# Four sign buffers and eight tail staging buffers in a fused Mamba and ternary-FFN kernel, with the delta loads issued from ScalarE's queue

**Trace summary.** How to read it: one execution, slowest core, us unless ns; L and a number is a source line. 1 busy time by engine, 2 the same in 40 slices (tenths; PEclk the granted TensorE clock), 3 DMA queues, 4 the chain that set the end, 5 groups by cost and what they waited for, 6 DMA issues and landing times.

```text
span 5226.3 us, 66358 instructions; the slowest of 8 cores (5189.2 to 5226.3 us)
## 1 busy us (share of the span) xinstructions
PE 4400.1 (84%) x20957; PEld 1930.1 (37%) x21376; DVE 4290.3 (82%) x3053; ACT 3136.7 (60%) x3372; POOL 558.0 (11%) x943
## 2 busy tenths in 40 slices
PE   6877657888798899999999866789899899987796
PEld 3433223333343344444444322334344344432242
DVE  7866566788788799899999765889999999976683
ACT  5555555777778578578587444647657567433332
POOL 1100000000000100100100100010110110111111
PEclk9988878999999999999999988899999999998898
DMA  9877778888777767767777787864564554688788
GB/s 231 195 161 191 198 192 210 210 200 200 206 216 218 238 207 218 240 200 223 235 209 213 213 187 175 207 178 128 138 158 134 143 145 133 160 171 171 165 165 137
DMA packets 391607, 982.20 MB, mean 188 GB/s; under 512 B 54496, under 2 KB 120032, under 8 KB 382816
## 3 DMA queue, kind: packets, MB, share of 16 engines
q0 software_dynamic: 132000, 426.31, 38.5%
q1 hardware_dynamic: 259264, 551.63, 34.5%
HBM read 865.19 MB, written 234.75 MB: 210 GB/s over the span
## 4 chain that ended last, share of the span: by engine, by line
DMA 32%; PE 23%; DVE 13%; ACT 12%; SPq 11%; issue 9%; another core or an unknown queue 0%; ACTq 0%; DVEq 0%; POOLq 0%; POOL 0%
PE P L1065 21%; DMA dnf<-early 10%; DMA guf<-early 10%; DVE arena L1304 7%; DMA arena<-dxsp 4%; ACT dA L1599 3%; SPq L788 3%; DMA zsp<-mid 3%; SPq L724 3%; ACT early L1531 3%; DMA mid<-xrow 2%; ACT L1599 1%; DVE arena L1287 1%; SPq L783 1%; SPq L771 1%
## 5 line engine op out<-in xcount | busy, mean ns | idle before, releaser
L1065 PE MATMUL P<-big,ring 128*128 128x512 bf16 x17765 | 4111.7, 390 | 554.5 <-ACT mid L1545 208.0
L1065 PEld LDWEIGHTS P<-big,ring 128*128 128x128 fp8e4 (+1 forms) x18176 | 1796.5, 100 | 2829.5 <-issue 849.9
L1297 DVE TENSOR_TENSOR_SCAN arena<-dA,arena 128x2048 bf16<-128x2048 f32 x256 | 1131.9, 4421 | 283.1 <-ACT dA L1599 282.4
L1599 ACT ACTIVATE dA<-arena,a_sb 128x1023 f32<-128x1023 bf16 (+1 forms) x1024 | 1119.4, 1142 | 279.7 <-DMA arena<-dsp 162.3
L1304 DVE TENSOR_TENSOR_SCAN arena<-dA,carry,arena 128x1024 bf16<-128x1024 f32 x512 | 1176.0, 2342 | 48.5 <-ACT dA L1599 48.2
L1531 ACT ACTIVATE early<-early 128x1024 fp8e4<-128x1024 f32 x384 | 400.3, 1050 | 756.2 <-DMA dnf<-early 400.9
L1287 DVE TENSOR_TENSOR arena<-arena 128x2048 bf16<-128x2048 bf16 x512 | 624.5, 1220 | 144.1 <-DMA arena<-dxsp 124.9
L1321 DVE TENSOR_TENSOR arena<-arena 128x2048 bf16<-128x2048 bf16 x512 | 625.6, 1222 | 0.1
L1599 ACT ACT_TABLE_LOAD x287 | 368.2, 1283 | 113.5 <-DVE arena L1304 106.9
L1569 ACT ACTIVATE mid<-P 128x512 f32<-128x512 f32 (+1 forms) x192 | 139.7, 732 | 432.3 <-PE P L1065 357.5
L1262 DVE SCALAR_TENSOR_TENSOR mid<-mid,small 128x1024 f32<-128x1024 f32 x192 | 246.0, 1281 | 112.5 <-ACT mid L1498 67.1
(11 more groups left out here) (89 smaller groups left out, 1544.5 us busy)
## 6 DMA issues: line engine op xcount, KB each, us to landing
early<-wgu SPq DMA_DIRECT2D x256, 512.0 KB, 9.5
ring<-guf POOLq DMA_DIRECT2D x256, 512.0 KB, 6.8
ring<-win POOLq DMA_DIRECT2D x128, 512.0 KB, 8.8
arena<-dsp SPq DMA_DIRECT2D x256, 256.0 KB
arena<-dxsp SPq DMA_DIRECT2D x256, 256.0 KB
early<-wd SPq DMA_DIRECT2D x128, 512.0 KB, 10.2
ring<-dnf POOLq DMA_DIRECT2D x128, 512.0 KB, 7.4
guf<-early SPq DMA_DIRECT2D x256, 128.0 KB, 9.8
```

Source lines behind the costliest of these rows:

```text
L1065: mm = e.matmul(out, w[:, o + k * 128:o + (k + 1) * 128], rhs[k], start=(k == 0 and first), stop=(k == len(rhs) - 1 and last))
L1297: e.tensor_tensor_scan(xb_flat[:, g % NXB, :], dA[:, g % 2, :], xb_flat[:, g % NXB, :], 0.0, ALU.mult, ALU.add).then_inc(S["scan"], 1)
L1599: m = e.activation(dA[:, g % 2, a * HL + c0:(a + 1) * HL], drep[:, q, c0:HL], AF.Exp, scale=a_flat[:, col + a:col + a + 1])
```

**Old kernel.**

- time, median of 3 runs (lowest to highest): 5375.68 us (5215.66 to 5541.94)
- the profiled execution, its own time: 5227.88 us
- span of its slowest core (the 8 cores: 5189.2 to 5226.3): 5226.3 us
- PE busy: 4400.1 us, 84%
- DVE busy: 4290.3 us, 82%
- ACT busy: 3136.7 us, 60%
- DMA: 982.20 MB, mean 188 GB/s
- mean granted TensorE clock of the slowest core: 0.927
- share of the chain that ended last: DMA, PE, DVE, ACT, SyncE's queue: 32%, 23%, 13%, 12%, 11%

**Computes.**

```python
# x: (8, 2048, 2048); one batch element per core
xn = layernorm(x)
return x + mamba(xn) + ffn(xn)

def mamba(h):                       # D_INNER 4096, D_STATE 16
    x, z = split(in_proj_w @ h)     # 2 x 4096 rows
    x = silu(conv4(x) + conv_b)     # depthwise, causal, 4 taps
    dt, B, C = split(x_proj_w @ x)  # 128 + 16 + 16
    delta = softplus(dt_proj_w @ dt + dt_proj_b)
    for t in range(2048):           # the scan
        s = s * exp(delta[t] * A) + delta[t] * B[t] * x[t]
        y[t] = sum_over_state(s * C[t])
    return out_proj_w @ ((y + x * D) * silu(z))

def ffn(x):                         # hidden 8192
    xq = activation_quant(rms_norm(x))
    p = silu(xq @ sign(W_g).T) * (xq @ sign(W_u).T)
    return p @ sign(W_d).T
```

**Change tried.** Signs get four lanes instead of two: the two new input buffers lie where the second convolution buffer was, so the second half's x projection has one convolution buffer from here on (`xpre1`, `cacc1`). The first 17 signs keep two lanes. The loads run four pieces ahead. `load_quad` is cut in two: the half for delta is issued by ScalarE at the head of a slot, the half for delta*x stays with SyncE. The tail's evictions get eight staging buffers in memory that the scan has left. Ahead of the slots, delta is stored before the tables are loaded, and the row loads stand at the head of SyncE's slot; `silu_x` of the second half runs ahead of the other evictions; some buffers move, and one statistic (`extremes(15)`, `scale_chain(3)`) runs after the last convolution.

```diff
+SIGN_LANE = [n % 2 if n < EARLY_SIGNS else n % 4 for n in range(N_SIGN)]
+SIGN_BEFORE = [max((m for m in range(n) if SIGN_LANE[m] == SIGN_LANE[n]), default=None) for n in range(N_SIGN)]
...
+        xpre1 = view(mid, 0, 1040, F32)
+        cacc1 = view(mid, 1040, 1024, F32)
+        sgfx = view(mid, 2080, 2048, F32, 2)
...
+        stage_t = [dA[:, a, b * HL:(b + 1) * HL] for a in range(2) for b in range(2)]
+        stage_t += [arena[:, a * HL:(a + 1) * HL] for a in range(4)]
...
             def signs(pieces):
                 for n in pieces:
-                    if n + 2 < N_SIGN and n not in (FIRST_SIGNS - 2, FIRST_SIGNS - 1):
-                        load_sign(n + 2)
+                    if n + 4 < N_SIGN:
+                        load_sign(n + 4)
                     store_sign(n)
...
-            load_row_again(8)
             store_bc(0)
+            store_delta(0)
             e.wait_ge(S["bcst"], 32)
             e.wait_ge(S["mm"], NT)
             tables_b(0, 0)
+            store_dx(0)
             tables_c(0, 0)
-            store_delta(0)
-            store_dx(0)
             for q in range(4):
-                load_quad(0, q)
+                load_dx_quad(0, q)
+            load_row_again(8)
...
                 if n >= 4 and i + 1 < TILES:
-                    load_quad(i + 1, n - 4)
+                    load_dx_quad(i + 1, n - 4)
...
                 j = ITEMS[n][2]
                 m = KDI + j
                 if s == 0:
-                    e.wait_ge(S["conv"], 3 * (m - 1))
-                    e.wait_ge(S["xs"], m - 1)
-                if j == 0 and s == 0:
                     e.wait_ge(S["conv"], 3 * m)
                     e.wait_ge(S["xs"], m)
...
             def sign(n):
-                stored(e, s_sld, n)
-                if n >= 2:
-                    stored(e, s_sst, n - 2)
-                e.activation(sg8[:, n % 2, :], sgf[:, n % 2, :], AF.Sign, saturate=False).then_inc(S["sgn"], 1)
+                e.wait_ge(s_sld[SIGN_LANE[n]], 16 * SIGN_NTH[n])
+                if SIGN_BEFORE[n] is not None:
+                    sign_stored(e, SIGN_BEFORE[n])
+                e.activation(sign_out(n), sign_in(n), AF.Sign, saturate=False).then_inc(S["sgn"], 1)
...
+            def load_quad(i, q):
+                if i > 0:
+                    e.wait_ge(S["exp"], HS * (i - 1) + q + 5)
+                e.wait_ge(S["dst"], 16 * (i + 1))
+                e.dma_start(out=drep[:, q, :], in_=half(dsp, i)[32 * q:32 * q + 32, :].partition_broadcast(4)).then_inc(
+                    s_dl[q], 16)
...
             for g in range(G + 1):
                 i, n = g // HS, g % HS
+                if n >= 4 and i + 1 < TILES:
+                    load_quad(i + 1, n - 4)
                 if g in Q_SCALE:
                     scale_rows(Q_SCALE[g])
+                for k in at_slot(g - 2):
+                    if ITEMS[k][0] == "x":
+                        silu_x(KDI + ITEMS[k][2])
```

More of the change, by code:

```diff
@@ L383, in sign_pieces @@
     return range(signs_due(g - 1), signs_due(g))
+SIGN_LANE = [n % 2 if n < EARLY_SIGNS else n % 4 for n in range(N_SIGN)]
+SIGN_BEFORE = [max((m for m in range(n) if SIGN_LANE[m] == SIGN_LANE[n]), default=None) for n in range(N_SIGN)]
+SIGN_NTH = [SIGN_LANE[:n + 1].count(SIGN_LANE[n]) for n in range(N_SIGN)]
 PARTS = [("n", t) for t in range(8)] + [("q", t) for t in range(8)]
@@ L398 @@
 MM_AT = {t: t if t < 4 else t + 4 for t in range(8)}
-MM_AT |= {8 + t: (21, 24, 26, 27, 28, 29, 30, 31)[t] for t in range(8)}
-SCALE_CHAIN_AT = {3: 0, 11: 1, 28: 2, 31: 3}
+MM_AT |= {8 + t: (21, 24, 26, 27, 28, 29, 30, 32)[t] for t in range(8)}
+SCALE_CHAIN_AT = {3: 0, 11: 1, 28: 2, 32: 3}
 NORM_CHAIN_AT = {16: 2, 21: 3}
@@ L406 @@
 TILES_OF_BN = {n: [t for t in BN_AT if BN_AT[t] == n] for n in range(N_X)}
-TILES_OF_MM = {n: [t for t in MM_AT if MM_AT[t] == n] for n in range(N_X)}
+TILES_OF_MM = {n: [t for t in MM_AT if MM_AT[t] == n] for n in range(N_X + 1)}
 Q_SCALE = {q_slot(t): t for t in range(8, 16)}
@@ L519, in build_program @@
         s_dl, s_dxl, s_xcl = lanes("dl", 4), lanes("dxl", 4), lanes("xcl", 3)
-        s_acc, s_accw, s_sld, s_sst = lanes("acc", 4), lanes("accw", 2), lanes("sld", 2), lanes("sst", 2)
+        s_acct = lanes("acct", 8)
+        s_acc, s_accw, s_sld, s_sst = lanes("acc", 4), lanes("accw", 2), lanes("sld", 4), lanes("sst", 4)
         s_xl, s_xnst, s_qst = lanes("xl", 3), lanes("xnst", 4), lanes("qst", 4)
@@ L527, in build_program @@
         dtb_sb = sb("dtb_sb", [128, KDI], F32)
-        cap_sb = sb("cap_sb", [128, KDI], F32)
         d_sb = sb("d_sb", [128, KDI], F32)
@@ L549, in build_program @@
         carry = sb("carry", [128, KDI, DS], BF16)
-        bcs = sb("bcs", [128, T], BF16)
+        sg8x = sb("sg8x", [128, 2, 1024], FP8)
         small = sb("small", [128, 656], F32)
@@ L590, in build_program @@
         cacc = view(mid, 2080, 2048, F32, 2)
+        xpre1 = view(mid, 0, 1040, F32)
+        cacc1 = view(mid, 1040, 1024, F32)
+        sgfx = view(mid, 2080, 2048, F32, 2)
         xcs = view(mid, 4128, 1536, BF16, 3)
         wxr = view(mid, 5664, 640, BF16, 8)
-        zs = view(mid, 0, 1024, BF16, 2)
-        row = view(mid, 1024, 2048, F32)
-        token = view(mid, 3072, 1024, BF16)
+        row = view(mid, 0, 2048, F32)
+        zs = view(mid, 4128, 1024, BF16, 2)
+        token = view(mid, 5152, 1024, BF16)
         stage = view(mid, 0, 2048, F32, 4)
         stage_w = view(mid, 0, 2048, F32, 2)
+        stage_t = [dA[:, a, b * HL:(b + 1) * HL] for a in range(2) for b in range(2)]
+        stage_t += [arena[:, a * HL:(a + 1) * HL] for a in range(4)]
         yt = view(mid, 2048, 3584, BF16, 2, 7)
@@ L606, in build_program @@
         magg = view(small, 624, 32, F32, NT)
+        cap_sb = view(small, 256, 32, F32)
         tln = [dA[:, i, :] for i in range(2)]
@@ L634, in stage_of @@
         def stage_of(x):
+            if x >= TAIL_EV:
+                return stage_t[(x - TAIL_EV) % 8]
             return stage_w[:, x % 2, :] if ev_wide(x) else stage[:, x % 4, :]
@@ L650, in slot, with sign_in, sign_out, sign_stored @@
             return i // KDI, j, r, q, (4 * j + q) * 4 + 2 * r
+        def sign_in(n):
+            return (sgf if SIGN_LANE[n] < 2 else sgfx)[:, SIGN_LANE[n] % 2, :]
+        def sign_out(n):
+            return (sg8 if SIGN_LANE[n] < 2 else sg8x)[:, SIGN_LANE[n] % 2, :]
+        def sign_stored(e, n):
+            e.wait_ge(s_sst[SIGN_LANE[n]], 16 * SIGN_NTH[n])
+        def signs_stored(e, n):
+            for lane in range(4):
+                last = max((m for m in range(n + 1) if SIGN_LANE[m] == lane), default=None)
+                if last is not None:
+                    sign_stored(e, last)
+        def bc_stage(p):
+            return dxs[:, 0:T] if p == 0 else xcs[:, 0, 0:T]
+        def xpre_of(n):
+            return xpre[:, n % 2, :] if n < KDI else xpre1
+        def cacc_of(n):
+            return cacc[:, n % 2, :] if n < KDI else cacc1
+        def half(t, i):
+            return t[i % KDI][:, i // KDI * HL:(i // KDI + 1) * HL]
         def stored(e, sems, n):
@@ L656, in ev_stored @@
         def ev_stored(e, x):
-            if ev_wide(x):
+            if x >= TAIL_EV:
+                stored(e, s_acct, x - TAIL_EV)
+            elif ev_wide(x):
                 stored(e, s_accw, x - N_NARROW)
@@ L719, in load_sign @@
                     e.wait_ge(s_xnst[3], 16)
-                if n >= 2:
-                    e.wait_ge(S["sgn"], n - 1)
+                if SIGN_LANE[n] >= 2 and SIGN_NTH[n] == 1:
+                    e.wait_ge(S["xs"], KDI)
+                if SIGN_BEFORE[n] is not None:
+                    e.wait_ge(S["sgn"], SIGN_BEFORE[n] + 1)
                 kind, i, o = sign_place(n)
                 src = (wgu if kind == "gu" else wd)[i][:, o:o + 1024]
-                e.dma_start(out=sgf[:, n % 2, :], in_=src).then_inc(s_sld[n % 2], 16)
+                e.dma_start(out=sign_in(n), in_=src).then_inc(s_sld[SIGN_LANE[n]], 16)
             def store_sign(n):
@@ L729, in store_sign, with early_signs @@
                 dst = (guf8 if kind == "gu" else dnf8)[i][:, o:o + 1024]
-                e.dma_start(out=dst, in_=sg8[:, n % 2, :]).then_inc(s_sst[n % 2], 16)
+                e.dma_start(out=dst, in_=sign_out(n)).then_inc(s_sst[SIGN_LANE[n]], 16)
+            def early_signs(pieces):
+                for n in pieces:
+                    if n + 2 <= EARLY_SIGNS and n not in (FIRST_SIGNS - 2, FIRST_SIGNS - 1):
+                        load_sign(n + 2)
+                    store_sign(n)
             def signs(pieces):
                 for n in pieces:
-                    if n + 2 < N_SIGN and n not in (FIRST_SIGNS - 2, FIRST_SIGNS - 1):
-                        load_sign(n + 2)
+                    if n + 4 < N_SIGN:
+                        load_sign(n + 4)
                     store_sign(n)
@@ L752, in tables_c @@
                                 in_=src.partition_broadcast(32)).then_inc(s_ct[r], 16)
-            def half(t, i):
```

(101 more changed lines are left out.)

14 lines of the change are left out of this document (6 added, 8 removed), and 2 rows, old and new, of the table names.

**Estimate beforehand.** In the slots VectorE and TensorE were taken as nearly full, losing mostly time in which ScalarE stands still. Sum: 5226 - 175 - 60 - 25 - 15 + 45 = 4996 us, about 5000 us, range 4880 to 5190 us.

**After the run.** Run time went down by 1.4%.

| | before | after |
|---|---|---|
| median (lowest to highest) | 5295.67 us (5210.76 to 5541.94), 4 runs | 5278.96 us (5131.11 to 5425.57), 4 runs |
| profiled execution, its own time | 5227.88 us | 5141.31 us |
| spans of the 8 cores, mean | 5206.9 us | 5128.9 us |
| mean granted clock of the slowest core | 0.927 | 0.930 |

Ratio after to before: 0.9858, 95% interval 0.9824 to 0.9891, so 1.4% faster. In some executions of both kernels one half of the chip ran at a lower clock, which lifts the medians, and the ratios and the times of executions given from here on leave those out. After took 5131 to 5145 us. 5000 us was forecast.

What follows compares the result with a forecast made beforehand.

Steps and rivals of the forecast that it cites:

- The step that failed first: In the slots: four lanes recover 40% of VectorE's 442 us of waits for ScalarE's exponentials and silu, about 175 us.
- The second failed step: In the slots: taking delta off SyncE's queue halves VectorE's 124.9 us wait for delta*x, a gain of 60 us.
- The third: In the tail: about half of the 50.0 us of waits for the output's DMA lies on the path, 25 us gained.
- The smaller terms: Delta stored earlier and rows loaded first gain 15 us; ScalarE's 256 DMA issues and the single convolution buffer cost 45 us.
- The rival named in the prediction: Sign stores are bound by DMA bandwidth; ScalarE's issues cost 137 us; about 5360 us; slower by over 2%: chance 0.06.

**Why the prediction was wrong.**

The direction was right. The size was not: 5000 us was forecast, in a range of 4880 to 5190 us, 4.4% below the kernel before. The kernel took 5131 to 5145 us and gained 1.4%, within the 2% to which the forecast gave a chance of 0.14; the recorded median, 5278.96 us, lies outside the range.

A slot below is one of the 512 steps of the scan, and a stage a run of slots; its time is the mean over the eight cores of one profiled execution; "after" is the kernel after. The sign is ScalarE's step that turns a piece of the FFN weights into fp8 signs.

The main cause of the outcome is the four sign buffers (lanes), and they act in one stage alone. With two lanes put back and all else kept, the ratio to the kernel before was 1.0039; with four it is 0.9858. In slots 79 to 312 four lanes took 1991 us instead of 2052 with delta on ScalarE's queue, and 1993 instead of 2077 with delta on SyncE's. In no other stage did the lanes gain more than about 8 us. Against this, the loads of delta in ScalarE's queue lost 12 to 15 us in slots 28 to 79 and 20 to 26 us in slots 454 to 511.

The step that failed first: "I take 40% of the 442 us, about 175 us". The lanes gave 61 us with delta on ScalarE's queue and 84 us with it on SyncE's. The prediction took VectorE's waits for ScalarE's exponentials (282.4 us) and for its silu (159.6 us) as following from ScalarE's waits for the sign's stores (739 us). It summed both over the whole span, never set them side by side by stage, and took a shorter wait for a gain of the same size.

- Of the 282.4 us, 214.8 us lie in slots 0 to 79, and of the 739 us only 102 us. With four lanes the 214.8 us became 211.5 us. ScalarE stood there for other things. Its waits in slots 0 to 79, before and then after (`guf<-early` is a sign's store, `zsp<-mid` a store of z, `mid<-xrow` a row load; us in total, times, longest us):

```profile
ACT early L1531 <- DMA guf<-early: 98.9, 22, 9.2
...
ACT L1545 <- DMA zsp<-mid: 68.6, 9, 21.6
...
ACT mid L1464 <- DMA mid<-xrow: 57.6, 6, 12.5
...
ACT mid L1545 <- DMA zsp<-mid: 28.8, 3, 18.9
...
ACT mid L1496 <- DMA zsp<-mid: 26.6, 1, 26.6
```

```profile
ACT mid L1597 <- DMA zsp<-mid: 96.3, 9, 24.8
...
ACT mid L1518 <- DMA mid<-xrow: 78.6, 7, 20.3
...
ACT mid L1548 <- DMA zsp<-mid: 39.5, 1, 39.5
...
ACT L1597 <- DMA zsp<-mid: 12.8, 2, 7.6
```

  The sign's 102 us went, and the waits for z's stores and the row loads grew from 182 to 227 us. That z's stores and the rows are what holds this stage was not tried by taking them away.

- In slots 79 to 312 the mechanism was right: VectorE's waits for ScalarE fell by 202 us. Over the whole span the two waits named fell from 442 to 274 us, by 168. That this is near the 175 us forecast is chance: 127 us of it are the silu's and 41 the exponentials', where 40% of each was taken. And 89 us came back as a new wait: for delta*x, from 11.1 to 99.9 us in these slots. With two lanes put back the same wait is 3.8 us, so the lanes bring it. Whether it is the greater number of 512 KB sign transfers in front of delta*x, or VectorE coming sooner to its input, was not separated.

The second failed step: "half of the 124.9 us of that wait is 60 us", from taking delta off SyncE's queue. Of the 124.9 us, 104.9 lie in slots 454 to 511. Measured, with four lanes, it is a loss: nothing in slots 79 to 312, 12 to 15 us lost in 28 to 79 and 20 to 26 us in 454 to 511. With the loads back on SyncE the last stretch took 529.3 us instead of 549.0 and 555.7; with delta switched back at slot 450 only, 534.2. In slots 79 to 312 the waits meant did get shorter (mean of the eight cores: VectorE's for delta*x 115 us instead of 130, ScalarE's for delta 23 instead of 158), but ScalarE's waits for the sign's stores rose from 85 to 199 us and the stage took no less time.

In slots 454 to 511 ScalarE's loads went out as far ahead of VectorE's input as SyncE's had (about 40 us in either kernel, worked out from the issue times, mean of the eight cores), yet transfers of the other queues slowed. With delta on SyncE's queue the evictions' 512 KB landed in 11.1 us and the weights' in 12.5, with delta on ScalarE's in 14.1 and 15.5 us (medians, mean of the eight cores); SyncE's own stores of delta took 22 and 45 us. ScalarE's wait for delta itself grew too, from 167 us to 193 and, in a second execution, 182.

Waits of TensorE, ScalarE and VectorE in slots 454 to 511, first with delta on SyncE's queue and four lanes, then after (`dxsp` is delta*x, `outT<-mid` an eviction, `ring<-wo` a weight load; the core shown of after is its slowest in this stretch):

```profile
DVE arena L1347 <- DMA arena<-dxsp: 116.0, 16, 19.2
...
ACT mid L1636 <- DMA outT<-mid: 22.6, 6, 6.9
...
PE P L1121 <- DMA ring<-wo: 18.4, 4, 11.4
...
DVE arena L1364 <- ACT dA L1666: 0.4, 1, 0.4
```

```profile
ACT mid L1627 <- DMA outT<-mid: 79.7, 13, 12.8
...
DVE arena L1338 <- DMA arena<-dxsp: 76.5, 17, 9.6
...
DVE arena L1355 <- ACT dA L1657: 57.2, 17, 10.4
...
PE P L1112 <- DMA ring<-wo: 51.2, 16, 7.7
```

VectorE's wait for delta*x did shrink by 40 us, as forecast, and 57 us for the exponentials took its place; ScalarE's wait for the evictions grew by 57 us and TensorE's for the weights by 33. On the mean of the eight cores these are 28 us less, then 38, 35 and 17 us more.

The Trainium skill, "DMA: Bandwidth & Descriptors", section "Queues, rings and completion order", says that each DMA engine takes turns between the queues that have work for it, a packet at a time. No run here shows such turns. The longer landings would fit them; the share of GpSimd's queue, 69.2% with one other large queue beside it and 65.7% with two, says nothing, as the same 64.7 MB are spread over 536 us and over 576 us.

The same page, section "Issuing engines are not separate DMA queues", says that issuing from several engines saves only the issuer's time, since all transfers end on the same 16 engines; with four lanes nothing was saved in slots 79 to 312 (1992.6 us with delta on SyncE's queue, 1990.9 and 1987.0 on ScalarE's). With two lanes the own queue gained 26 us there, which the issuer's time can hold: SyncE spent 94 us of that stage on issuing these loads when it had them.

What slows the other queues stays open. It may be the number of queues; it may be that SyncE held these loads back, for its 24 issues took 104 to 110 us in slots 454 to 511 and ScalarE's 16 us, so that more was under way at once. No run parts these, nor the queue from the engine that issues. The order in ScalarE's program is a small part: with the loads issued 3 us earlier the stretch took 540.2 us on the four cores that can be compared, against 552.3 and 550.1, and the evictions landed as late as before.

The third: in the tail, "about half lies on the path that ends, 25 us". The stretch behind slot 511 went from 91.7 to 85.9 us. ScalarE's wait for the output's DMA fell from 50.0 to 4.1 us, but the evictions only queue further on: in the tail a transfer of 512 KB out of the two old buffers landed in 6.7 us, out of the eight new ones in 23.4 and 24.7 us, with the DMA engines 86% busy in both kernels and 12.5 and 12.6 MB moved. So the wait was a sign of the limit, not the limit. Lines of after's tail:

```profile
q0 software_dynamic: 4226, 12.56, 86.1%
...
outT<-dA POOLq DMA_DIRECT2D x8, 512.0 KB, 23.4
outT<-arena POOLq DMA_DIRECT2D x8, 512.0 KB, 24.7
```

The smaller terms: delta stored and rows loaded first were to bring 15 us, and slots 0 to 28 fell by 7.6 us, with one execution of before to compare with. The single convolution buffer and ScalarE's 256 issues were to cost 45 us; with both main parts undone and the single buffer kept, slots 28 to 79 took 627.8 us against 632.9 before, so the buffer costs nothing that shows. The rival named in the prediction, that four lanes fill as two did and nothing is gained, was wrong: the sign's waits fell from 739 to about 195 us.

By stage, on the mean of the cores, the time changed by +2.4 us up to slot 0, -7.6 in slots 0 to 28, -0.7 in 28 to 79, -88.0 in 79 to 312, +0.5 in 312 to 454, +21.2 in 454 to 511 and -5.8 us behind slot 511: together -78 us.

**What to carry to other kernels.**

Before a wait on an engine off the critical path is turned into a gain, set it beside the critical engine's idle time stage by stage: here three quarters of VectorE's waits for the exponentials lay where only a seventh of the sign's waits did. And ask what the critical engine will wait for next: with four lanes 89 of the 202 us that it no longer waited for ScalarE came back as a wait for delta*x. Where the DMA engines were 80 to 86% busy here, the tail took 6 us less with eight buffers, and another queue lost 20 to 26 us in the output projection.

**What the runs showed of the hardware that was not expected.**

Another hardware queue carrying 4% of the DMA engines' time, with the same bytes in total, went with longer landings in GpSimd's queue in slots 454 to 511: from 11.0 to 11.2 us in four kernels without it to 13.5 to 14.1 us in three executions with it for the evictions, and from 12.3 to 12.9 us to 14.7 to 15.5 us for the weights (medians, mean of the eight cores). The queue that lost these loads did not get faster: SyncE's stores of delta took 44 to 45 us instead of 20 to 25. The two parts of the change don't add up: delta's own queue was worth 26 us in slots 79 to 312 with two sign lanes and nothing with four. An issue of a 256 KB load by ScalarE takes 0.51 to 0.52 us in its queue, and the 72 of the 256 that fall in slots 312 to 454 left no trace there: that stage took 1102 us with and without them, with VectorE 98% busy.
